# A layer of router, attention and experts: chunk 0's stacks in column halves, tile 0's turned products earlier, and a new order in the second router

## The chip, the cores and the metric

The kernel runs on one core of a Trainium2 chip, in one launch. The metric is the time of one execution on the device in microseconds (us); lower is better. The engines are called PE (TensorE, matrix products), DVE (VectorE), ACT (ScalarE), POOL (GpSimd) and SP (SyncE, which here only issues DMAs). PEld is PE's loading of weights. They run side by side, each through its own list of instructions in order, and wait for one another at semaphores.

## The reference, cut to what matters

```python
x = x + 0.5 * moe(layernorm(x))          # router: softmax(x @ Wr), one expert of 8 (the last is none)
x = x + block(layernorm(x))              # attention with a window of 125, then a feed-forward part
x = x + 0.5 * moe(layernorm(x))

def moe(x):
    probs = softmax(x @ Wr); p, ind = top_1(probs)
    out = 2.0 * p * sum_j (swiglu(x, Wu[j], Wg[j], Wd[j]) * (ind == j))     # j = 0..6
    return out + swiglu(x, Wu_s, Wg_s, Wd_s)                                # the shared expert

def block(x):
    h = layernorm(x) * w + b;  Q, K, V = h @ wq.T, h @ wk.T, h @ wv.T       # 16 heads of 8
    Q, K = Q * cos + rotate_half(Q) * sin, K * cos + rotate_half(K) * sin
    s = Q @ K.T / sqrt(8) + mask            # query t sees keys t-124 .. t
    ...
```

There are 2048 tokens of 128 numbers; the hidden width is 512.

## The kernel before

The program has four stages, one after another: `moe` with tag m1, `attention`, `ffn`, and `moe` with tag m2. The tokens are 16 tiles of 128 (NT), in 4 chunks of 4 tiles (CH). Within a stage every engine has a function of its own that writes out its order of work.

**The start of attention.** Q and K of a chunk are projected (`proj`, four products of 128x512, the second and fourth for the turned halves), multiplied with the rotary tables on DVE, and split into three bf16 parts. For chunk 0 the split is made by DVE and ACT (`sum0`, `rest0`, `last0`, `cast`), for the later chunks by POOL (`split_part`, five steps for each of q and k). The parts are then copied by DMAs of SP into two stacks, `qs` and `ks`, in which six products of parts (PRODUCTS) lie in different partitions, so that one product over the stack gives the score in nearly full precision. A stack takes six DMAs of 128 KB. For chunk 0 `first_stacks` (L1007 and on) issues each DMA as soon as its part is ready: q's six, then k's six, each counted by `s_stack`. While they run, PE does two `pe_down` of the shared expert and then `keep_busy`, nine products whose results nobody reads (BUSY_STACK). PE's first scores wait for both stacks of chunk 0.

**The order in attention.** `attention_timeline` gives each job a due time, sorts them, and every engine walks the sorted list for its own jobs. There are 64 units k (4 for each tile of queries). `scores(k)` on PE makes the scores of 4 heads; DVE takes each head's maximum over the keys (L1266, four for each unit); PE may run ahead of DVE by a limited number of banks, so scores(k) waits for maxima of scores(k-1). When a tile has all its maxima, POOL splits them into bf16 parts (`max_split`, L1087 to L1090), PE turns them (`max_turn`, L1361), ACT copies them (L1124) and SP writes them with two DMAs as extra rows of the q stack (`max_rows`, L1038). Then `mask(k)` (L1421) and `turned(k)` (L1441) make the same scores with queries and keys exchanged, less the maximum, ACT takes the exponential (L1147), and `values(k)` (L1458) multiplies with V. The due time of scores(k) is 2k; of mask and turned 2k + 16 (LAG), of values two more. Tile 0's max_split is due at 9, its max_turn at 10.5, its V product at 14. Projections, turns, max_turn, V and output products share one bank (`pM`, the jobs bank): each waits until the one before it in the list has been read. Between tiles 0 and 1 the list also has chunk 1's turn and projections, and POOL's splits of chunk 1, its `comb(2)` and `norm(2)`.

**The second router.** In `moe` with tag m2 three of the four chunks are already turned (they come from `ffn`). PE begins with the first gate and up product of the shared expert (`pe_up(0)`), the router's logits of chunks 0, 1 and 2 (L632, eight products of 128x8 each), the turn of chunk 3 (L625), and, when ACT has copied it (L364), the logits of chunk 3. Then come pe_up(1), the ranks (L666, L668) after DVE's one-hot table (L473 to L486), pe_up(2) to pe_up(5), and the index product (L676). DVE makes from the ranks each token's slot (L500 to L512), its tile and lane (L513 to L516), and a table of lanes (L527, 16 instructions); between them stand the shared expert's products gate times up (`dve_mult`, L152). pe_up(k) needs the bank that dve_mult(k-2) has read. After the index product come the fetch of token rows by POOL and the experts. The first router, with tag m1, has the same parts, with `keep_busy` of four products (BUSY_ROWS) between its turns and logits.

Of the kernel before, what the change touches and what calls it, by code (L numbers as in the profile page):

```python
# [13 lines left out]
P = 128  # L14
# [3 lines left out]
CH = 4  # L18
# [9 lines left out]
HD = D // HEADS  # L28
# [130 lines left out]
                                 ).then_inc(self.added, 1)  # L159


BUSY_FIRST, BUSY_ROWS, BUSY_STACK = 9, 4, 9
FRONT = 2
FRONT_STEPS = HC * FRONT + 4
EXP_BEHIND = 6
# [27 lines left out]
def moe(nc, C, W, x_sb, z, tag, x_in, x_out):  # L193
# [6 lines left out]
    first = x_in is not None  # L200
# [3 lines left out]
    with ctx:  # L204
# [84 lines left out]
        if not first:  # L289
            combined = sem("combined")  # L290
            s_out = sem("out_stored")
        s_rows = sem("row_of_slot_ready")

        block = ctx.enter_context(nc.Block(no_gpsimd_drain=True))

# [35 lines left out]
        @block.gpsimd  # L331
        def _(pool):
            pool.wait_ge(C.s_const, 16)
            for g in range(NORM_FROM, NCH):
                pool.wait_ge(s_vareps, g - NORM_FROM + 1)
                pool.tensor_tensor(rstd[:, CH * g:CH * g + CH], mv[:, CH * g:CH * g + CH, 1],
                                   C.c[:, Consts.HALF:Consts.HALF + CH], ALU.pow).then_inc(s_rstd, 1)

            def fetch_rows(i):
                if i >= AHEAD:  # L340
                    pool.wait_ge(s_xs[i % AHEAD], fetched_ahead[i % AHEAD] + 16 * (i // AHEAD))
                pool.indirect_dma_start(xs[:, i, :], None, C.h_dram[tag],  # L342
                                        bass.IndirectOffsetOnAxis(fetch[:, i:i + 1], 0)).then_inc(s_xs[i % AHEAD], 16)

            pool.wait_ge(s_stored, 16 * NCH)
            pool.wait_ge(s_fetch, 1)
            for i in range(AHEAD):
                fetch_rows(i)
            pool.wait_ge(s_rows, 1)
            pool.wait_ge(C.s_zeroed[tag], 16)  # L350
            for i in range(NS - LEFT if first else NS):
                scatter_result(pool, C, tag, i)
                if i + AHEAD < NS:
                    fetch_rows(i + AHEAD)
# [82 lines left out]
        def _(dve):  # L437
# [55 lines left out]
            if first:  # L493
# [16 lines left out]
                                      base[:, :].unsqueeze(1).to_broadcast([P, NT, NE]), ALU.add))  # L510
            ch.link(dve.tensor_tensor(at[:, :, :], at[:, :, :], onehot[:, 0:NT, :], ALU.mult))
            ch.link(dve.tensor_reduce(slot[:, :], at[:, :, :], AX.X, ALU.add))  # L512
            ch.link(dve.tensor_copy(put_at[:, :], slot[:, :]))  # L513
            ch.link(dve.tensor_scalar(tile_at[:, :], put_at[:, :], TILE_BITS, None, ALU.bitwise_and))
            dve.tensor_tensor(lane[:, :], put_at[:, :], tile_at[:, :], ALU.subtract).then_inc(s_tile, 1)
# [3 lines left out]
            dve.tensor_tensor(in_tile[:, :, 0, :], hot_tile[:, :, :],  # L519
                              C.c[:, Consts.TILE_NO:Consts.TILE_NO + NT].unsqueeze(2).to_broadcast([P, NT, NS]),  # L520
                              ALU.mult)
            shared.dve_mult(dve, 1 if first else 2)
            ahead = 2 if first else 3
            for t in range(NT):
                if t == NT // 2:
# [16 lines left out]
            def rows_of_slots():  # L542
                ch.link(dve.scalar_tensor_tensor(no_row[:, :], row_id[:, :], 0.0, C.c[:, Consts.NO_ROW:Consts.NO_ROW + NS],
                                                 ALU.is_equal, ALU.mult))
                dve.scalar_tensor_tensor(C.row_of[:, :], row_id[:, :], -float(P), no_row[:, :], ALU.add, ALU.add
                                         ).then_inc(s_rows, 1)

            expert = []

# [63 lines left out]
        def _(pe):  # L613
# [35 lines left out]
            else:  # L649
                shared.pe_up(pe, 0)  # L650
                logits(0)
                logits(1)
                logits(2)
                turn(0)
            if first:
                logits(2)
            logits(3)
            if first:
                pe.wait_ge(C.s_w[1], 16 * 3)
# [101 lines left out]
UNIT = 2  # L761
LAG = 16
RING = 3
VALUES_AFTER = 2
FIRST_LATER = 0

# [22 lines left out]
def attention_timeline():  # L791
# [7 lines left out]
    ev = []  # L799
    for k in range(NK):  # L800
        ev.append((UNIT * k, 0, ("scores", k)))
        ev.append((UNIT * k + LAG, 0.5, ("mask", k)))
        ev.append((UNIT * k + LAG, 1, ("turned", k)))

        ev.append((UNIT * k + LAG + VALUES_AFTER + (FIRST_LATER if k % SPT == 0 else 0), 2, ("values", k)))
    for t in range(NT):
        k = UNIT * SPT * t
        ev.append((k + 9, 0, ("max_split", t)))
        ev.append((k + MAX_AT, 3, ("max_turn", t)))
        ev.append((k + MAX_AT + 0.2, 3, ("max_rows", t)))  # L810
        ev.append((k + V_AT, 1.5, ("v", t)))
        done = k + LAG + VALUES_AFTER + UNIT * SPT
        ev.append((done - 0.9, 3, ("drain", t)))
        for s in range(3):
# [39 lines left out]
def attention(nc, A, C, W, x_sb, z):  # L854
# [3 lines left out]
    with ctx:  # L858
# [61 lines left out]
        s_chunk = sem("chunk_combined")  # L920
        s_sum = sem("sums_ready")
        s_cast = sem("parts_cast")
        s_fill = [sem(f"stack_rows_filled{k}") for k in range(2)]
        s_va = sem("v_ones_set")
        s_full = sem("job_bank_full")
# [28 lines left out]
        def split_part(eng, ch, c, which, i):  # L954
# [3 lines left out]
            if i == 0:  # L958
                eng.wait_ge(s_rope, 4 * c + 2 * which + 2)
                if c >= 1:  # L960
                    eng.wait_ge(s_stack[which], stacked(which, c))
                eng.tensor_tensor(p1, a, b, ALU.add)
            if i == 1:
                ch.link(eng.tensor_tensor(a, a, b, ALU.add))
# [21 lines left out]
        def _(sp):  # L986
# [20 lines left out]
            def first_stacks():  # L1007
                for which in range(2):
                    to = qs[:, 0, :, :] if which == 0 else ks[:, :, 0, :]
                    for part in range(3):  # L1010
# [3 lines left out]
                            sp.wait_ge(s_split[which], 1)  # L1014
                        for m, k in enumerate((Q_PARTS, K_PARTS)[which]):
                            if k == part:
                                sp.dma_start(to[m:P:HD, :, :], split[which][:, k, :]).then_inc(s_stack[which], 16)

            def stack(c, which):
                if c == 0:  # L1020
# [300 lines left out]
        def _(pe):  # L1321
# [57 lines left out]
            def scores(k):  # L1379
                t, b = divmod(k, SPT)  # L1380
                c, j = divmod(t, CH)
                if k % (SPT * CH) == 0:
                    for which in range(2):
                        pe.wait_ge(s_stack[which], stacked(which, c + 1))
                if k == 0:
                    pe.wait_ge(s_fill[0], 16 * 2 * len(SPARE))
                    pe.wait_ge(s_fill[1], 16 * RING * len(SPARE))
                if k >= 1:
# [391 lines left out]
```

## Time and profile before

| what | value |
|---|---|
| time, median of 3 runs | 452.91 us (449.15 to 453.28) |
| time of the profiled execution | 452.43 us |
| its span, first to last instruction | 450.3 us |
| PE busy | 402.7 us, 89% of the span |
| DVE, ACT, POOL busy | 263.0, 214.5, 183.2 us |
| mean granted clock of TensorE | 0.962 |

The span is the time from the first to the last instruction on the core; the time of the execution has some 2 us around it. Times in the trace are counted from the span's start. The granted clock is a share of full speed, 2.4 GHz; 0.5 is 1.2 GHz. Busy time of PE is modelled from the starts of its products, so two rows can overlap a little.

### The profile page before, as it was taken

What the parts mean: (1) busy time and instruction counts of PE and PEld (TensorE: products, weight loads), DVE (VectorE), ACT (ScalarE), POOL (GpSimd) and SP (SyncE); (2) the same over time, 40 slices, a digit from 0 to 9 for tenths busy, and PEclk for the clock granted to TensorE, in tenths of its full rate; (3) what the DMA queues carried; (4) which work ended last, traced back from release to release, by engine and by line L of the source; (5) the groups of instructions that cost most, each with busy time, mean ns of one, the idle gap of its engine ahead of it and who ended that gap; (6) DMA issues with size and microseconds to landing.
All of it is one profiled execution on the core that took longest, in us unless ns stands there. A gap on an engine that the chain in (4) does not pass through costs nothing. (4 is left out here: it accounts for less than half of the span.)

```text
span 450.3 us, 12629 instructions
## 1 busy us (share of the span) xinstructions
PE 402.7 (89%) x4844; PEld 299.2 (66%) x4844; DVE 263.0 (58%) x1088; ACT 214.5 (48%) x475; POOL 183.2 (41%) x241
## 2 busy tenths in 40 slices
PE   4999999998996678888889898869988999999996
PEld 2648999995472245565556666537863669999966
DVE  5693444453784676778677775164747734444525
ACT  1431555553323255667767878754322424555540
POOL 2106277744422940684562012044310422777430
PEclk9999999999996588999999999999988999999999
DMA  8995011211961131032032000000030100112124
GB/s 285 391 325 129 12 52 51 48 30 59 244 162 51 39 110 47 4 99 62 4 84 79 5 5 5 5 1 0 1 94 0 25 23 10 51 50 46 32 74 143
DMA packets 36330, 33.06 MB, mean 73 GB/s; under 512 B 4944, under 2 KB 30544, under 8 KB 36176
## 3 DMA queue, kind: packets, MB, share of 16 engines
q1 hardware_dynamic: 31056, 24.92, 18.7%
q0 software_dynamic: 2816, 5.77, 5.0%
q10 hardware_dynamic: 2400, 1.59, 1.2%
q8 instruction: 38, 0.62, 0.6%
q14 instruction: 20, 0.16, 0.1%
HBM read 17.65 MB, written 8.13 MB: 57 GB/s over the span
## 5 line engine op out<-in xcount | busy, mean ns | idle before, releaser
L1266 DVE CUSTOM_DVE_ANT_0 att_shared_sg<-att_scores,masks 128x188 bf16<-128x188 f32 (+1 forms) x256 | 74.0, 345 | 25.6 <-PE att_scores L1406 21.4
L706 PE MATMUL m_bank<-m_xsT,m_expert_up 128*128 128x128 f32 x704 | 85.6, 275 | 0.0
L706 PEld LDWEIGHTS m_bank<-m_xsT,m_expert_up 128*128 128x128 f32 x704 | 82.0, 192 | 0.0
L1147 ACT ACTIVATE att_shared_aT<-att_turned 128x512 f32<-128x512 f32 (+1 forms) x128 | 67.8, 583 | 25.6 <-PE att_turned L1441 25.1
L179 POOL DMA_INDIRECT m_results<-expert_results,row_of_slot x44 | 49.5, 1126 | 51.7 <-ACT expert_results L412 40.4
L588 DVE TENSOR_TENSOR m_aT<-m_bank,m_sg 128x512 f32<-128x512 f32 x44 | 30.4, 691 | 63.3 <-ACT m_sg L423 63.3
L342 POOL DMA_INDIRECT m_xs<-m_normed_rows,m_fetch x44 | 42.8, 972 | 51.9 <-DVE m_fetch L539 39.1
L718 PE MATMUL m_bank<-m_expert_down,m_aT 128*128 128x128 f32 x352 | 46.7, 276 | 1.0 <-DVE m_aT L588 1.0
L718 PEld LDWEIGHTS m_bank<-m_expert_down,m_aT 128*128 128x128 f32 x352 | 42.8, 192 | 1.4 <-DVE m_aT L588 1.4
L1458 PE MATMUL att_out<-att_shared_aT,att_v_ones 128*16 128x128 f32 x992 | 40.3, 279 | 3.5 <-issue 1.8
L395 ACT ACTIVATE m_xsT<-m_bank 128x128 f32<-128x128 f32 x44 | 12.2, 277 | 61.5 <-PE m_bank L695 61.5
L145 ACT ACTIVATE m_sg<-m_bank 128x512 f32<-128x512 f32 x24 | 14.3, 596 | 37.3 <-PE m_bank L127 36.6
L1458 PEld LDWEIGHTS att_out<-att_shared_aT,att_v_ones 128*16 128x16 f32 x992 | 22.0, 96 | 14.9 <-issue 6.3
L126 PE MATMUL m_bank<-moe_hT,Wg_s 128*128 128x512 f32 x48 | 26.4, 633 | 2.8 <-DVE m_shared_aT L152 1.8
L152 DVE TENSOR_TENSOR m_shared_aT<-m_bank,m_sg 128x512 f32<-128x512 f32 x24 | 16.4, 686 | 19.3 <-ACT m_sg L145 19.3
L423 ACT ACTIVATE m_sg<-m_bank 128x512 f32<-128x512 f32 x44 | 25.9, 589 | 3.5 <-PE m_bank L706 3.5
L405 ACT ACTIVATE m_expert_down<-Wd 128x512 f32 x44 | 27.4, 623 | 0.0
L1406 PE MATMUL att_scores<-att_k_stack,att_q_stack 64*64 64x188 bf16 (+1 forms) x480 | 22.7, 266 | 4.1 <-DVE att_mx L1266 4.0
L127 PE MATMUL m_bank<-moe_hT,Wu_s 128*128 128x512 f32 x48 | 25.4, 612 | 0.0
L1441 PEld LDWEIGHTS att_turned<-att_q_stack,att_k_stack 64*64 64x64 bf16 x992 | 20.9, 111 | 3.3 <-issue 0.2
L137 PEld LDWEIGHTS m_bank<-Wd_s,m_shared_aT 128*128 128x128 f32 x192 | 22.0, 192 | 1.4 <-issue 1.4
L1421 PE MATMUL att_turned<-masks,identb 64*64 64x376 bf16 (+1 forms) x256 | 22.5, 341 | 0.2 <-ACT att_shared_aT L1147 0.2
(199 smaller groups left out, 686.3 us busy)
## 6 DMA issues: line engine op xcount, KB each, us to landing
att_q_stack<-att_split SPq DMA_DIRECT2D x24, 128.0 KB
att_k_stack<-att_split SPq DMA_DIRECT2D x24, 128.0 KB
m_results<-zeros SPq DMA_DIRECT2D x2, 1024.0 KB, 15.4
z_rows<-m_results SPq DMA_DIRECT2D x8, 256.0 KB, 4.0
Wg<-L_ffn_Wg SPq DMA_DIRECT2D x1, 1792.0 KB, 9.3
Wu<-L_ffn_Wu SPq DMA_DIRECT2D x1, 1792.0 KB, 15.1
x_rows<-L_attn_x SPq DMA_DIRECT2D x4, 256.0 KB, 5.0
m_normed_rows<-h_rows ACTq DMA_DIRECT2D x4, 256.0 KB, 10.1
```

The lines of the kernel that those rows point to most:

```text
L126: pe.matmul(self.pG[k % n], self.W.Wgs[:, P * j:P * j + P], self.hT[:, self.rows(c)], start=True, stop=True)
L127: pe.matmul(self.pU[k % n], self.W.Wus[:, P * j:P * j + P], self.hT[:, self.rows(c)], start=True, stop=True).then_inc(self.up_done, 1)
L179: pool.indirect_dma_start(C.y_dram[tag], bass.IndirectOffsetOnAxis(C.row_of[:, i:i + 1], 0), C.ys[:, i % 4, :], None).then_inc(C.y_stored[ ...
L342: pool.indirect_dma_start(xs[:, i, :], None, C.h_dram[tag], bass.IndirectOffsetOnAxis(fetch[:, i:i + 1], 0)).then_inc(s_xs[i % AHEAD], 16)
L405: act.activation(wdn[:, i % 2, :], W.Wd[:, bass.ds(expert[i] * HID, HID)], ACT.Copy).then_inc(e_wdn, 1)
L423: act.activation(sg[:, i % 2, :], pG[i % 2][:, :], ACT.Silu).then_inc(e_silu, 1)
L588: dve.tensor_tensor(aT[:, i % 2, :, :], pU[i % 2][:, :].rearrange("p (c r) -> p c r", r=P), sg[:, i % 2, :].rearrange("p (c r) -> p c r", ...
L706: last = pe.matmul(bank_of[i % 2][:, P * c:P * c + P], wup[:, i % 2, k, P * c:P * c + P], xsT[:, i % 2, :], start=True, stop=True)
L718: last = pe.matmul(pY[i % 2][:, 0:P], aT[:, i % 2, c, :], wdn[:, i % 2, P * c:P * c + P], start=c == 0, stop=c == HC - 1)
L1147: act.activation(dst, src, ACT.Exp).then_inc(s_exp, 1)
L1266: dve.tensor_tensor_reduce(junk[:, n % 4, keys], pS[bank % 3][:, i, keys], table, 1.0, -3e38, ALU.add, ALU.max, mx[:, t % 4, col:col + 1]) ...
L1458: last = pe.matmul(pO[32 * g:32 * g + 2 * HD, P * b:P * b + P], va[:, (t - s) % 3, 4 * b + g, :], pt[:, (2 * k + r) % 4, i, s, :], start=s ...
```

## The change

Three things are changed.

1. `first_stacks` issues each of chunk 0's twelve DMAs for columns 0 to 255 only (FIRST_COLS, tiles 0 and 1), counted by a new semaphore `s_first`, and after them twelve more for columns 256 to 511, counted by `s_stack`. Scores(0) waits for `s_first`, scores(8) (tile 2) for `s_stack`. The first split step of chunk 1 waits for both. To keep the number of semaphores, `s_rows` is dropped and its signal counted in `s_eid`.
2. Tile 0's mask and turned are due at 12.5, 15.4, 18.3 and 21.2 instead of 16, 18, 20 and 22, values two later, max_split(0) at 7.2 instead of 9, max_turn(0) at 8.7 instead of 10.5, V of tile 0 at 11.5 instead of 14. In PE's list max_turn(0) now stands ahead of scores(5), turned(0) between scores(6) and scores(7), values(0) and turned(1) ahead of scores(8), turned(2) after scores(9), turned(3) after scores(10). In POOL's list max_split(0) stands ahead of the last two split steps of q.
3. In the second router two `keep_busy` products stand between the logits of chunks 0 and 1, the logits of chunk 2 come after the turn of chunk 3, and dve_mult(2) moves from behind `in_tile` to ahead of `put_at`.

```diff
-BUSY_FIRST, BUSY_ROWS, BUSY_STACK = 9, 4, 9
+BUSY_FIRST, BUSY_ROWS, BUSY_STACK, BUSY_LOGITS = 9, 4, 9, 2
...
             ch.link(dve.tensor_reduce(slot[:, :], at[:, :, :], AX.X, ALU.add))
+            if not first:
+                shared.dve_mult(dve, 2)
             ch.link(dve.tensor_copy(put_at[:, :], slot[:, :]))
...
-            shared.dve_mult(dve, 1 if first else 2)
+            if first:
+                shared.dve_mult(dve, 1)
             ahead = 2 if first else 3
...
                 shared.pe_up(pe, 0)
                 logits(0)
+                keep_busy(pe, C, pY[0][:, :], BUSY_LOGITS)
                 logits(1)
-                logits(2)
                 turn(0)
-            if first:
-                logits(2)
+            logits(2)
             logits(3)
...
+FIRST_COLS = 2 * P
 VALUES_AFTER = 2
-FIRST_LATER = 0
+TURNED_FIRST = (12.5, 15.4, 18.3, 21.2)
+MAX_FIRST, V_FIRST = 8.7, 11.5
...
-        ev.append((UNIT * k + LAG, 0.5, ("mask", k)))
-        ev.append((UNIT * k + LAG, 1, ("turned", k)))
+        at = TURNED_FIRST[k] if k < SPT else UNIT * k + LAG
+        ev.append((at, 0.5, ("mask", k)))
+        ev.append((at, 1, ("turned", k)))
...
                 if c >= 1:
                     eng.wait_ge(s_stack[which], stacked(which, c))
+                if c == 1:
+                    eng.wait_ge(s_first, 16 * 2 * PRODUCTS)
...
-                                sp.dma_start(to[m:P:HD, :, :], split[which][:, k, :]).then_inc(s_stack[which], 16)
+                                sp.dma_start(to[m:P:HD, :, 0:FIRST_COLS], split[which][:, k, 0:FIRST_COLS]
+                                             ).then_inc(s_first, 16)
+                for which in range(2):
+                    to = qs[:, 0, :, :] if which == 0 else ks[:, :, 0, :]
+                    for m, k in enumerate((Q_PARTS, K_PARTS)[which]):
+                        sp.dma_start(to[m:P:HD, :, FIRST_COLS:], split[which][:, k, FIRST_COLS:]
+                                     ).then_inc(s_stack[which], 16)
...
-                if k % (SPT * CH) == 0:
+                if k == SPT * FIRST_COLS // P or (c and k % (SPT * CH) == 0):
                     for which in range(2):
                         pe.wait_ge(s_stack[which], stacked(which, c + 1))
                 if k == 0:
+                    pe.wait_ge(s_first, 16 * 2 * PRODUCTS)
                     pe.wait_ge(s_fill[0], 16 * 2 * len(SPARE))
```

## Rows read from the trace of the kernel before

**Rows 1.** The page: busy time by engine, and the clock in 40 slices.

```profile
PE 402.7 (89%) x4844; PEld 299.2 (66%) x4844; DVE 263.0 (58%) x1088; ACT 214.5 (48%) x475; POOL 183.2 (41%) x241
...
PEclk9999999999996588999999999999988999999999
```

**Rows 2.** Windows at attention's start: busy us by engine, clock, DMA share.

```profile
134.00:136.00 2.00, 0.04 (x4) 0.07 (x8) 0.38 (x1) 0.00 (x0) 0.00 (x0) 1.00 0.47 133
138.00:160.00 22.00, 16.53 (x140) 6.15 (x144) 13.17 (x79) 6.22 (x16) 15.58 (x20) 0.50 0.16 49
```

**Rows 3.** Timeline of PE: start us, us, operation, idle before and its releaser.

```profile
135.96 0.31 PE L1401 MATMUL att_scores<-att_k_stack,att_q_stack 64*64 64x128 bf16 x8 [1.98 <-issue]
...
137.78 2.07 PE L1350 MATMUL att_jobs<-moe_hT,att_paired_weights 128*128 128x512 f32 x2 [0.93 <-ACT moe_hT L1110]
...
151.83 0.30 PE L1361 MATMUL att_jobs<-identb,att_mx_parts 128*48 128x128 bf16 x1
152.68 0.53 PE L1406 MATMUL att_scores<-att_k_stack,att_q_stack 64*64 64x188 bf16 x8 [0.55 <-DVE att_mx L1266]
...
156.05 0.42 PE L1441 MATMUL att_turned<-att_q_stack,att_k_stack 64*64 64x128 bf16 x8
...
167.30 0.22 PE L1361 MATMUL att_jobs<-identb,att_mx_parts 128*48 128x128 bf16 x1 [2.09 <-POOL att_mx_parts L1090]
```

**Rows 4.** SP's queue: timeline, then three lines' issues (ns min/median/max).

```profile
130.18 3.85 SPq L1017 DMA_DIRECT2D att_k_stack<-att_split  x6
...
L1017 SPq DMA_DIRECT2D att_k_stack<-att_split x6: 597/606/612, 130.2 to 133.4; - x6
...
L1038 SPq DMA_DIRECT2D att_q_stack<-att_mx_rows x32: 697/699/907, 152.5 to 282.0; - x32
...
L992 SPq DMA_DIRECT2D att_rotary<-sin_table x4: 424/432/435, 112.9 to 168.1; - x4
```

**Rows 5.** Timeline of POOL: chunk 1's first split, comb's end, last part of max_split(2).

```profile
143.58 1.26 POOL L962 TENSOR_TENSOR att_split<-att_rope 128x512 bf16<-128x512 f32 x1 [9.68 <-DVE att_rope L1232]
...
158.73 1.27 POOL L1076 TENSOR_TENSOR x_rows<-x_rows,z_rows 128x512 f32<-128x512 f32 x1
...
166.93 0.22 POOL L1090 TENSOR_TENSOR att_mx_parts<-att_mx_rest,att_mx_parts 128x16 bf16<-128x16 f32 x1
```

**Rows 6.** Timeline of DVE: the rotary product that frees the jobs bank.

```profile
149.72 0.69 DVE L1232 SCALAR_TENSOR_TENSOR att_rope<-att_jobs,att_rotary 128x512 f32<-128x512 f32 x1 [2.22 <-PE att_jobs L1350]
```

**Rows 7.** Windows at the second router, columns as in rows 2.

```profile
334.00:336.00 2.00, 1.39 (x13) 1.15 (x12) 0.83 (x2) 0.57 (x1) 0.00 (x0) 0.84 0.44 133
...
342.00:344.00 2.00, 2.00 (x17) 1.22 (x16) 1.63 (x6) 0.20 (x1) 0.00 (x0) 0.95 0.00 0
```

**Rows 8.** Timeline of PE in the second router.

```profile
332.16 2.74 PE L632 MATMUL m_bank<-Wr,moe_hT 128*128 128x8 f32 x24
...
336.08 1.87 PE L632 MATMUL m_bank<-Wr,moe_hT 128*128 128x8 f32 x8 [0.69 <-ACT moe_hT L364]
...
341.47 1.04 PE L668 MATMUL m_bank<-m_onehot,ones 128*128 128x128 bf16 x16
...
347.63 1.12 PE L126 MATMUL m_bank<-moe_hT,Wg_s 128*128 128x512 f32 x2 [1.58 <-DVE m_shared_aT L152]
...
351.35 0.56 PE L676 MATMUL m_bank<-m_in_tile,m_hot_lane 128*128 128x44 bf16 x16
```

**Rows 9.** Timeline of DVE in the second router.

```profile
333.12 1.11 DVE L459 TENSOR_SCALAR h_rows<-x_rows,m_mv,m_rstd 128x128 f32<-128x128 f32 x4 [1.19 <-POOL m_rstd L336]
...
337.99 0.29 DVE L473 TENSOR_REDUCE m_top<-m_bank 128x16 f32<-128x128 f32 x1 [3.16 <-PE m_bank L632]
...
342.84 0.15 DVE L500 COPY m_tiles<-m_bank 128x8 f32<-128x8 f32 x1
```

**Rows 10.** Timeline of PE in the first router: filler, turn, logits.

```profile
15.75 1.02 PE L96 MATMUL m_bank<-masks,identb 128*128 128x512 bf16 x4
...
17.05 1.91 PE L632 MATMUL m_bank<-Wr,moe_hT 128*128 128x8 f32 x16
```

More of the change, by code:

```diff
@@ L291, in moe @@
             s_out = sem("out_stored")
-        s_rows = sem("row_of_slot_ready")
         block = ctx.enter_context(nc.Block(no_gpsimd_drain=True))
@@ L348, in _ @@
                 fetch_rows(i)
-            pool.wait_ge(s_rows, 1)
+            pool.wait_ge(s_eid, 2)
             pool.wait_ge(C.s_zeroed[tag], 16)
@@ L545, in rows_of_slots @@
                 dve.scalar_tensor_tensor(C.row_of[:, :], row_id[:, :], -float(P), no_row[:, :], ALU.add, ALU.add
-                                         ).then_inc(s_rows, 1)
+                                         ).then_inc(s_eid, 1)
             expert = []
@@ L801, in attention_timeline @@
         ev.append((UNIT * k, 0, ("scores", k)))
-        ev.append((UNIT * k + LAG, 0.5, ("mask", k)))
-        ev.append((UNIT * k + LAG, 1, ("turned", k)))
-        ev.append((UNIT * k + LAG + VALUES_AFTER + (FIRST_LATER if k % SPT == 0 else 0), 2, ("values", k)))
+        at = TURNED_FIRST[k] if k < SPT else UNIT * k + LAG
+        ev.append((at, 0.5, ("mask", k)))
+        ev.append((at, 1, ("turned", k)))
+        ev.append((at + VALUES_AFTER, 2, ("values", k)))
     for t in range(NT):
         k = UNIT * SPT * t
[L808 to L811, printed above, removed]
+        at = k + MAX_AT if t else MAX_FIRST
+        ev.append((at - 1.5, 0, ("max_split", t)))
+        ev.append((at, 3, ("max_turn", t)))
+        ev.append((at + 0.2, 3, ("max_rows", t)))
+        ev.append((k + V_AT if t else V_FIRST, 1.5, ("v", t)))
         done = k + LAG + VALUES_AFTER + UNIT * SPT
@@ L922, in attention @@
         s_cast = sem("parts_cast")
+        s_first = sem("first_columns_stacked")
         s_fill = [sem(f"stack_rows_filled{k}") for k in range(2)]
```

## The prediction

> **What bounds the kernel now.** I read the page first: PE is busy for 89% of the span, so a gap or a slow stretch of PE is what to look for, and the line PEclk has two dips, one before the middle of the span and one late [rows 1]. The windows by 2 us give them their places. Where attention begins, PE is empty at 134 to 136 us, and the granted clock is 0.50 from 138 to 160 us, that is 1.2 GHz where 1.00 is 2.4 [rows 2]. In the second router the clock falls in 334 to 336 and is back at 342 [rows 7]. The change touches these two places.
>
> At the first place the timeline of PE shows it empty for 1.98 us, from the end of the filler at 133.98, and the first scores start at 135.96, released by nothing that the profile names [rows 3]. The queue of SP names it: the last stack DMA is issued until 134.03 (130.18 + 3.85) and lands some 1.9 us later [rows 4]. Behind that, PE is not what sets the pace. At 167.30 PE has been empty for 2.09 us, and max_turn(2) was released by POOL [rows 3]. POOL's own timeline is full from 143.58 to 160.00: ten split steps of both stacks of chunk 1 (about 12.1 us), two max_splits (1.0 each), one comb (2.3), then DVE's statistics, norm(2), and max_split(2), which ends at 167.15 [rows 5]. This chain starts when DVE has the second rotary product of chunk 1. So PE has 2 us of slack in this stretch, POOL none.
>
> At the second place everything is one chain through PE and DVE, up to the index product at 351.35, from which PE runs on without a real gap to the end (between the stalls named here). In it: 24 logits at 0.107 us, a turn, 8 logits at half clock (1.87), the gate and up products of pe_up(1) at half clock (from 337.95 to the ranks at 341.5), the slot arithmetic on DVE from 342.84, and a stall of 1.58 us in front of 347.63, where pe_up(4) waits for DVE's product dve_mult(2) [rows 8, 9].
>
> The sum is made against the profiled execution: 452.43 us, of which the span is 450.3 and 2.1 lies around it. That is 0.5 under the median shown (452.91).
>
> **The change part by part.**
> *Stacks in halves.* Twelve DMAs become 24. What a DMA costs SP is not its bytes: 128 KB take 0.60 us, the 6 KB of a max row 0.70, the 256 KB of a table 0.43 [rows 4]. A half of 64 KB lies between: at 0.43 the last first half would be issued 2.3 us sooner, and the filler's end (133.98) would cap the gain at 2.0 us; at 0.70 it would be 1.2 us later. The nearest row is the same pattern with twice the columns, so I take 0.60, no change of the issue, and only the landing of the last one shorter: half of some 0.6 us of moving, so 0.3 us. Scores(0) starts at about 135.66: **-0.3** (ends -2.0 and +1.2). The Trainium skill (DMA: Bandwidth & Descriptors, Anatomy of one DMA) gives a transfer a fixed part and bytes over 436 GB/s, measured for GpSimd's queue; by it the halves would save 0.15 us.
>
> The twelve second halves occupy SP for 12 x 0.64 = 7.7 us, to 141.8, landed by 143.7. Behind them in SP's queue stand the tables for chunk 2 (needed after 170) and max_rows(0) (not before 150). POOL's split (1,0,0) needs only the q half, landed near 139.5, and starts at 143.58; split (1,1,0) starts at 150.59; scores(8) needs both at 155. All covered: 0.
>
> *Tile 0's turned products earlier.* Nothing is added or taken out of PE; mask, turned and values of four units move from behind scores 8 to 11 to between 6 and 11. Max_split(0) goes ahead of two split steps, so max_turn(0) is no longer held by scores 5; it waits for the jobs bank, which DVE frees near 150.4 (149.72 + 0.69) [rows 6]: at 150.1 rather than 151.83. From there to turned(0) the old path (copy, two row DMAs, landing) takes at most the 4.2 us from 151.83 to 156.05 [rows 3], and the mask ahead of turned(0) filled the last 0.4 of them; I take 3.8, so the rows are there at 153.9. PE reaches turned(0) at about 153.1 (scores(6) at 152.68 less 0.3, 0.3 for its issue, 0.4 for the mask), so it stands up to 0.8 us with scores(7) behind it, and DVE stands for that. POOL's max_split(1) needs the maxima of scores(7): then they are ready at 156.4, and POOL comes free at 156.3 (156.6 less 0.3). POOL's chain is not moved, neither up nor down: PE's gain in idle time before 157 goes into its slack of 2.1 us. **0** at equal clock (ends -0.6, if DVE reaches the statistics as comb(2) ends, and +1.5, if the rows land late).
>
> *Clock of this stretch.* PE's empty time stays 1.7 us, so I expect the fall near 137 again. If it did not fall, the two first projections would take 1.12 us each, as a product of this shape does at full clock [rows 8], and not 2.07 [rows 3], with turn and copy some 2.3 us before POOL's start, and that goes through whole: -2.3.
>
> *Router.* The two fillers cost 0.43 us (0.21 each, as four in the first router take 15.75 to 16.61 [rows 10]). They lie ahead of turn(0), whose rows DVE has ready at 334.2 [rows 9]: turn(0) now comes after 332.33 + 0.86 + 0.43 + 0.86 = 334.48, before it came at 334.90. So it is 0.4 earlier and the fillers are free; logits(2) runs under ACT's copy, where PE was empty for 0.69 us [rows 8]. Logits(3) end at 336.7 at full clock; before, 337.95. Then at full clock: DVE's one-hot chain (2.06 us, as before [rows 9]) ends at 338.8; pe_up(1) ends at 338.4 (1.72 us where it took 3.6); ranks 338.9 to 339.5 (before 341.5 to 342.4); the slot arithmetic starts at 339.7 for 342.84: **-3.1**. Dve_mult(2) then stands in it at +0.6 and is missing further down: pe_up(4) no longer stalls at 347.63, but pe_up(5) and the index product wait for dve_mult(3), and the sum of DVE's work ahead of that is the same [rows 9]. So this edit alone gives 0.1; PE's stall moves from before pe_up(4) to before pe_up(5). The index product comes 3.2 us earlier if the clock holds, and the rest of the kernel with it.
>
> The clock decides. Before, from 332.33 to 337.95 PE had little but logits, and it fell at 335.4 (0.84 over 334 to 336) [rows 7]. The first router, with 0.86 us of filler between its groups, shows no dip in the clock line through 16 logits after a turn (1.9 us) [rows 1, 10]. Here only 0.43 us of filler stand in the thin stretch, with 3.1 us of logits and turn behind them. I expect a fall in part of the executions, and later than before: at 336.3 the logits end at 337.1 and pe_up(1), at half, at 340.7, 0.8 us before its old end of 341.6; at 337.0 1.6 us remain, at 337.5 2.1. Middle of these: **-1.6**.
>
> *s_rows merged into s_eid*: the same instruction signals; 0.
>
> **Sum:** -0.3 + 0 - 1.6 = -1.9: 452.43 - 1.9 = 450.5 us.
>
> **The rivals.**
> A. *The router's clock holds*: -3.2 - 0.3 gives 448.9. For it: the first router. Against it: half its filler. The Trainium skill (TensorE: Matmul & The Clock Gate, Part 4: PE-mode transpose) says transposes do not count as busy for the gate; by that, turn(0) does not help, and the fall is likelier. No row here separates a turn from logits, and my chances do not use it.
> B. *Both clocks hold* (or the half DMAs are issued faster, so that PE's gap closes): -3.2 - 0.3 - 2.3 gives 446.6. For it: the ends of the DMA price. Against it: issue times that do not follow bytes.
> C. *Only the stacks' landing*: the clock falls at 335.4 as before, logits 2 and 3 and pe_up(1) stay at half, DVE's chain is the same length: 452.1.
> D. *Slower: the row wait takes POOL along.* Turned(0) now stands ahead of scores(7). If its row DMAs land later than 153.9, PE waits, DVE gets no scores(7), max_split(1) starts late, and with it comb(2), norm(2) and everything from 167.30. It decides from the point where scores(7)'s maxima come after 156.3, which my sum already touches. With 1.5 us more, and a router as in C: 452.43 - 0.3 + 1.5 = 453.6. For it: POOL has no slack there. Against it: the path is at most 4.2 us long in the trace.
>
> **How the numbers follow.** Chances: forecast 0.42, A 0.28, B 0.11, C 0.11, D 0.08. The range reaches to B and to D: 446.9 to 453.4. A change of 1% (4.5 us, about what a measurement tells here) is 448.4: B whole, a good half of A by the spread of the runs (449.15 to 453.28) and little of the forecast give 0.29 for faster; slower by 1% (457.4) lies beyond D: 0.03; same 0.68.
>
> **What would show it.** Right: SP's stack DMAs still at 0.60 us each, the last first half issued until about 134; scores(0) near 135.7; the clock at half again by 138; max_turn(0) near 150 and turned(0) near 154 with DVE waiting for PE before scores(7); POOL full from 143.3 to 159.7 and PE empty before max_turn(2) as before; in the router pe_up(4) without a stall and one before pe_up(5); the index product 1 to 3 us earlier. Wrong: half DMAs at 0.3 to 0.4 us, scores(0) at 134; a clock of 1.00 across 138 to 150; a POOL gap ahead of max_split(1); the index product where it was.

## The result, and the profile after

| kernel | median, us | fastest to slowest of the runs compared | ratio to before, 95% interval |
|---|---|---|---|
| before | 452.75 | 449.15 to 455.2 (20 runs) | |
| changed | 450.16 | 447.25 to 454.11 (20 runs) | 0.9936 (0.9914 to 0.9957) |

The change takes 0.64%, or 2.9 us. The forecast was 450.5, within 1% of before. The profiled execution of the changed kernel took 448.23 us, 1.9 under its own median, and lies nearer to case B than to the median: 4.2 less than the profiled one of before. Keep that in mind while reading it. A second profile of the same kernel (after_again) stands among the experiments.

The page of the changed kernel, two of its lines:

```profile
PE 399.0 (89%) x4846; PEld 298.0 (67%) x4846; DVE 262.9 (59%) x1088; ACT 214.8 (48%) x475; POOL 183.4 (41%) x241
...
PEclk9999999999999767999999999989999999999999
```

PE's busy time is 3.7 us shorter [rows 1] with two fillers more in it. The first dip now begins one slice later, in the 14th (145 us on) where it was the 13th; the late one (two slices from 326 us on before) is gone. A new small one is in the 27th, 290 to 301 us. The windows of the changed kernel say so in numbers; columns as in [rows 2]:

```profile
134.00:148.00 14.00, 7.89 (x66) 2.90 (x63) 8.75 (x50) 4.12 (x10) 6.50 (x11) 1.00 0.35 104
150.00:160.00 10.00, 8.15 (x143) 4.24 (x139) 6.76 (x45) 3.18 (x10) 7.45 (x10) 0.50 0.35 98
164.00:172.00 8.00, 6.72 (x95) 4.60 (x99) 3.33 (x20) 2.98 (x7) 1.21 (x6) 0.50 0.23 69
328.00:348.00 20.00, 17.25 (x102) 10.08 (x100) 14.45 (x62) 6.57 (x11) 1.01 (x1) 1.00 0.18 54
```

The clock is full over 134 to 148, where it was 0.50 from 138 on [rows 2], falls only at about 150, and comes back at 160 for a short time. From 328 to 348, the whole router, it never falls [rows 7].

SP's queue of the changed kernel:

```profile
130.38 3.80 SPq L1025 DMA_DIRECT2D att_k_stack<-att_split  x6
134.23 3.81 SPq L1030 DMA_DIRECT2D att_q_stack<-att_split  x6
138.08 3.81 SPq L1030 DMA_DIRECT2D att_k_stack<-att_split  x6
143.38 0.34 SPq L1000 DMA_DIRECT2D att_rotary<-cos_table  x1
```

Six halves take 3.8 us, as six whole ones did: some 0.64 us each with the gaps, and the last first half is issued until 134.18, where the last whole one was until 134.03 [rows 4]. The forecast's choice (the issue does not follow the bytes) is what the row shows. The second halves are out by 141.89, and the rotary table behind them leaves at 143.38, long before its use.

PE at the start of attention in the changed kernel:

```profile
135.73 0.31 PE L1416 MATMUL att_scores<-att_k_stack,att_q_stack 64*64 64x128 bf16 x8 [1.24 <-issue]
...
137.55 1.12 PE L1364 MATMUL att_jobs<-moe_hT,att_paired_weights 128*128 128x512 f32 x2 [0.93 <-ACT moe_hT L1124]
...
146.38 0.24 PE L1375 MATMUL att_jobs<-identb,att_mx_parts 128*48 128x128 bf16 x1 [0.56 <-DVEq L1249]
...
149.80 0.42 PE L1456 MATMUL att_turned<-att_q_stack,att_k_stack 64*64 64x128 bf16 x8 [0.86 <-DMA att_q_stack<-att_mx_rows]
...
164.60 0.27 PE L1375 MATMUL att_jobs<-identb,att_mx_parts 128*48 128x128 bf16 x1 [1.91 <-POOL att_mx_parts L1104]
```

Scores(0) start 1.55 us after the end of the last issue where it was 1.93 (135.96 less 134.03): 0.4 for the shorter landing, 0.3 forecast. That holds in every profile without added fillers in attention: 1.53 to 1.56 in the eight with halves, 1.93 to 1.95 in the four with whole stacks. Max_turn(0) comes at 146.38, and turned(0) stands 0.86 us for the row DMA, forecast up to 0.8. The first projection takes 1.12 and not 2.07 [rows 3]. POOL in the same stretch, its first split, its comb and the last part of max_split(2):

```profile
141.45 1.26 POOL L970 TENSOR_TENSOR att_split<-att_rope 128x512 bf16<-128x512 f32 x1 [7.04 <-DVE att_rope L1246]
...
156.63 1.27 POOL L1090 TENSOR_TENSOR x_rows<-x_rows,z_rows 128x512 f32<-128x512 f32 x1
...
164.23 0.22 POOL L1104 TENSOR_TENSOR att_mx_parts<-att_mx_rest,att_mx_parts 128x16 bf16<-128x16 f32 x1
```

POOL starts 2.1 us earlier than in [rows 5] and ends max_split(2) 2.7 earlier, at 164.45; it is still what PE waits for, 1.91 us at 164.60. But the clock is at half from 164 to 172, as the windows show, and proj(2,0) is only 1.15 us earlier than before (175.50 against 176.65).

PE in the second router of the changed kernel:

```profile
331.84 0.59 PE L96 MATMUL m_bank<-masks,identb 128*128 128x512 bf16 x2
...
333.64 1.91 PE L634 MATMUL m_bank<-Wr,moe_hT 128*128 128x8 f32 x16
...
337.70 0.23 PE L667 MATMUL m_bank<-m_onehot,before 128*128 128x136 bf16 x1 [0.33 <-DVE m_onehot L485]
...
341.94 1.12 PE L126 MATMUL m_bank<-moe_hT,Wg_s 128*128 128x512 f32 x2
...
345.33 1.12 PE L126 MATMUL m_bank<-moe_hT,Wg_s 128*128 128x512 f32 x2 [1.41 <-DVE m_shared_aT L152]
...
347.16 0.56 PE L677 MATMUL m_bank<-m_in_tile,m_hot_lane 128*128 128x44 bf16 x16
```

The logits after the turn (16 in one row, 1.91) are all at full clock, the ranks wait 0.33 us for the one-hot table, pe_up(4) at 341.94 has no stall, and pe_up(5) at 345.33 has one of 1.41, as forecast. From pe_up(0) at 329.24 to the index product at 347.16 are 17.92 us, against 20.98 before (330.37 to 351.35 in [rows 8]): -3.06. From the index product to the end both take the same, 98.9. So the 4.2 us of this pair of profiles are 1.1 up to the router and 3.1 in it.

### The profile page after: what moved, and what is told of

Read it like the earlier page. It is cut to its first block and busy times, and to the rows that moved or that the text cites. A ratio compares the mean times of both kernels' runs of the same rounds, so it can differ in the third digit from the quotient of the medians.

```text
span 446.1 us, 12647 instructions
## 1 busy us (share of the span) xinstructions
PE 399.0 (89%) x4846; PEld 298.0 (67%) x4846; DVE 262.9 (59%) x1088; ACT 214.8 (48%) x475; POOL 183.4 (41%) x241
## 5 line engine op out<-in xcount | busy, mean ns | idle before, releaser
L1473 PE MATMUL att_out<-att_shared_aT,att_v_ones 128*16 128x128 f32 x992 | 41.2, 284 | 4.8 <-issue 2.0
L126 PE MATMUL m_bank<-moe_hT,Wg_s 128*128 128x512 f32 x48 | 25.5, 613 | 2.6 <-DVE m_shared_aT L152 1.6
L1421 PE MATMUL att_scores<-att_k_stack,att_q_stack 64*64 64x188 bf16 (+1 forms) x480 | 23.1, 266 | 2.4 <-DVE att_mx L1280 2.4
L127 PE MATMUL m_bank<-moe_hT,Wu_s 128*128 128x512 f32 x48 | 24.5, 592 | 0.0
L1456 PE MATMUL att_turned<-att_q_stack,att_k_stack 64*64 64x128 bf16 x992 | 22.7, 209 | 0.9 <-DMA att_q_stack<-att_mx_rows 0.9
```

The costliest lines, as they stand in the source:

```text
L126: pe.matmul(self.pG[k % n], self.W.Wgs[:, P * j:P * j + P], self.hT[:, self.rows(c)], start=True, stop=True)
L127: pe.matmul(self.pU[k % n], self.W.Wus[:, P * j:P * j + P], self.hT[:, self.rows(c)], start=True, stop=True).then_inc(self.up_done, 1)
L1456: last = pe.matmul(banks[r][HALF * g:HALF * g + HALF, i, s, span], keys[:, at:at + HALF], qs[rows, c % 2, SH * b + i, P * j + span.start:P ...
L1473: last = pe.matmul(pO[32 * g:32 * g + 2 * HD, P * b:P * b + P], va[:, (t - s) % 3, 4 * b + g, :], pt[:, (2 * k + r) % 4, i, s, :], start=s ...
```

## The experiments

All ratios are to the kernel before, run beside it on the same chip, with 95% intervals. There were three such series, each on another chip: router_only, attention_only, no_fillers and mult_back; old_order, whole_stacks, clock_held and clock_held_after; the last four. No kernel leaves work out; fillers are products that nobody reads. "Router length" is from pe_up(0) to the index product in the profile of the run: one execution each, while the ratios come from 6 to 12, and the profiled one need not be typical: router_only's (452.47) is the slowest of its six, attention_only's (455.88) the slowest of its twelve, and no_fillers' (452.90) is 2.6 over its median. "R" is the router part (fillers, order of logits, dve_mult), "H" the halves, "O" tile 0's order.

**Parts alone.** Router_only puts change 3 on the kernel before; attention_only takes it out of the changed kernel, so it has changes 1 and 2. The diff of attention_only against the changed kernel (router_only has the lines with a minus, on the kernel before):

```diff
-            if not first:
-                shared.dve_mult(dve, 2)
             ch.link(dve.tensor_copy(put_at[:, :], slot[:, :]))
...
-            if first:
-                shared.dve_mult(dve, 1)
+            shared.dve_mult(dve, 1 if first else 2)
...
-                keep_busy(pe, C, pY[0][:, :], BUSY_LOGITS)
                 logits(1)
+                logits(2)
                 turn(0)
-            logits(2)
+            if first:
+                logits(2)
```

> The kernel before with the router's three edits alone (two fillers, logits of chunk 2 after the turn, dve_mult(2) ahead of put_at). My theory (the router gives most, through its clock): 1.5 to 3 us under before; in the profile the index product 17.9 us after pe_up(0) starts where the clock holds (21.0 before), the stall before pe_up(5). Rival (the attention part carries the gain): within 0.5 us of before.

> The changed kernel with the router as before: stacks in halves and tile 0's order alone. My theory: 0.4 us less from the landing and up to 2 us more in those executions whose clock holds through chunk 1's projections, so 0.3 to 1 us under before in the median; the index product 21 us after pe_up(0). Rival (attention carries the gain): 2 us or more under before.

Router_only: 0.9906 (0.9869 to 0.9943), 448.48 us. Attention_only: 1.0025 (0.9998 to 1.0052), 453.86 us. The router part gives 4 us and more than the whole change; the attention part gives nothing back and rather costs 1 us. Both differ from the sum's terms. The router of router_only, PE:

```profile
336.67 1.91 PE L635 MATMUL m_bank<-Wr,moe_hT 128*128 128x8 f32 x16
338.43 1.48 PE L126 MATMUL m_bank<-moe_hT,Wg_s 128*128 128x512 f32 x2
339.70 1.91 PE L127 MATMUL m_bank<-moe_hT,Wu_s 128*128 128x512 f32 x2
...
349.57 1.13 PE L126 MATMUL m_bank<-moe_hT,Wg_s 128*128 128x512 f32 x2 [1.41 <-DVE m_shared_aT L152]
```

Here the clock falls all the same, after the logits: the gate product of pe_up(1) takes 1.48 and the up product 1.91 instead of 1.1, and the router length is 19.13. The same place in attention_only, with the old router:

```profile
332.02 1.10 PE L126 MATMUL m_bank<-moe_hT,Wg_s 128*128 128x512 f32 x2 [1.00 <-PEq L1497]
...
349.58 1.78 PE L126 MATMUL m_bank<-moe_hT,Wg_s 128*128 128x512 f32 x2 [1.92 <-DVE m_shared_aT L152]
...
354.81 0.56 PE L675 MATMUL m_bank<-m_in_tile,m_hot_lane 128*128 128x44 bf16 x16
```

From 332.02 to 354.81, 22.79 us. The stall before pe_up(4) is 1.92 us where it was 1.58 [rows 8], and behind it the gate product takes 1.78 instead of 1.12: the clock falls a second time. So the old router has a dearer form than the profiled execution of before showed. In attention the clock of attention_only stays at half over the whole of this window, where before had it full from about 161 to 168:

```profile
140.00:172.00 32.00, 25.57 (x322) 12.49 (x323) 20.92 (x132) 9.68 (x24) 18.89 (x28) 0.50 0.33 95
```

**Within the router part.** No_fillers sets BUSY_LOGITS to 0; mult_back moves dve_mult(2) back.

```diff
-BUSY_FIRST, BUSY_ROWS, BUSY_STACK, BUSY_LOGITS = 9, 4, 9, 2
+BUSY_FIRST, BUSY_ROWS, BUSY_STACK, BUSY_LOGITS = 9, 4, 9, 0
```

> The changed kernel without the two fillers; the order of logits and turn and dve_mult(2) stay. My theory: the clock falls in the router as before, the index product 20.3 to 21 us after pe_up(0), the time 1.5 to 2.5 us over the changed kernel. Rival (the order of the logits and the place of dve_mult(2) give the router's gain, the fillers nothing): as fast as the changed kernel, index product at 18 us.

> The changed kernel with dve_mult(2) back behind in_tile. My theory: within 0.3 us of the changed kernel; the stall of PE goes back to before pe_up(4), about as long as the one before pe_up(5), and the index product stays within 0.2 us of 17.9 us after pe_up(0) where the clock holds. Rival (the moved product removes a stall of 1.6 us): 1 to 1.6 us over the changed kernel.

No_fillers: 0.9956 (0.9919 to 0.9993), router length 20.78. Mult_back: 0.9947 (0.991 to 0.9983), router length 17.91, its stall of 1.42 back in front of pe_up(4). PE of no_fillers:

```profile
335.46 2.99 PE L634 MATMUL m_bank<-Wr,moe_hT 128*128 128x8 f32 x16
...
350.02 1.13 PE L126 MATMUL m_bank<-moe_hT,Wg_s 128*128 128x512 f32 x2 [1.41 <-DVE m_shared_aT L152]
```

Sixteen logits take 2.99 us where the changed kernel takes 1.91, so the clock falls among them; the stall before pe_up(5) is 1.41 again. The router length is what was expected, the time is not: no 1.5 to 2.5 us over the changed kernel. Without fillers the profile loses most of the gain, but the median keeps 3 of 4 us over attention_only (0.9956 against 1.0025). One profile isn't the median, and what the fillers are worth by themselves (0.9956 against 0.9936, some 1 us) is not separated by the intervals. So inside the router part it stays open how much is the fillers and how much the new order of logits and turn. The place of dve_mult(2) is worth nothing that shows, 0.1 forecast: only the stall's place follows it.

**Within the attention part, with the new router.** Old_order is the changed kernel with tile 0's old due times (R and H); whole_stacks is the changed kernel with whole stack DMAs (R and O).

```diff
-TURNED_FIRST = (12.5, 15.4, 18.3, 21.2)
-MAX_FIRST, V_FIRST = 8.7, 11.5
+TURNED_FIRST = (16, 18, 20, 22)
+MAX_FIRST, V_FIRST = 10.5, 14
```

```diff
-                                sp.dma_start(to[m:P:HD, :, 0:FIRST_COLS], split[which][:, k, 0:FIRST_COLS]
-                                             ).then_inc(s_first, 16)
...
+                                sp.dma_start(to[m:P:HD, :, :], split[which][:, k, :]).then_inc(s_stack[which], 16)
```

> The changed kernel with tile 0's mask, turned, values, max and V back at their old due times: stacks in halves and the router alone. The run with the attention part alone came out 1 us over before, and its clock stayed at half until 172 where before has it back at 161. Theory (tile 0's new order thins out PE's work at 156 to 161, so full speed comes back later): 1 to 1.5 us under the changed kernel, about 448.5, and in the profile full clock again by 162 if it fell near 137. Rival (the 24 DMAs cost the microsecond): no faster than the changed kernel.

> The changed kernel with chunk 0's stacks in whole DMAs again: router and tile 0's order alone. Theory (the order costs, the halves give 0.4 us): 0.4 us over the changed kernel, scores(0) 1.9 us after the last stack DMA is issued, and the order's long half clock stays. Rival (the halves cost): 1 us under the changed kernel.

Old_order: 0.9875 (0.984 to 0.9909), from six runs. Whole_stacks: 0.9968 (0.9937 to 0.9998). By these two the new order looks like a cost and the halves like a gain. SP's queue of whole_stacks shows the landing by itself:

```profile
130.79 3.90 SPq L1022 DMA_DIRECT2D att_k_stack<-att_split  x6
```

Issued until 134.69, scores(0) at 136.62: 1.93 us, as before.

**Without the router part.** To see whether that holds with the old router too, order_alone (O) and halves_alone (H), by the same edits on attention_only; and the changed kernel and old_order again, since 0.9875 was surprising.

> The kernel before with tile 0's new order alone: whole stacks, old router. Theory from the runs so far (the order costs, against my forecast of nothing): 2 to 2.5 us over before. Rival (the order costs nothing, and the differences between the eight runs were the scatter of the clock): within 0.8 us of before.

> The kernel before with the stacks in halves alone: old order, old router. Theory (halves are worth their landing, 0.4 us, and a little clock): 0.4 to 1.4 us under before; the last first half issued as late as before, scores(0) 1.5 us after it rather than 1.9. Rival (24 DMAs cost): at or over before.

> The changed kernel again, beside the next one on the same chip: 0.9936 of before within 0.004. Its profile is one more sample of where the clock falls: in the router index product 17.9 us after pe_up(0) if it holds, 19 or more if not.

> Router and halves with tile 0's old order, again. Theory (the order costs): 1.5 to 3 us under the changed kernel in the same call. Rival (scatter): within 1 us of it.

Order_alone: 1.0062 (1.0025 to 1.0099). Halves_alone: 1.0019 (0.9985 to 1.0053), so the gain of 0.4 to 1.4 us that was expected does not show. The changed kernel again: 0.994 (0.9901 to 0.9979). Old_order again: 0.996 (0.993 to 0.999). It was expected 1.5 to 3 us under the changed kernel and came out 0.9 us over it, run beside it, so here the theory that the order costs missed. The result doesn't overlap with its own first one either: a ratio carries more from one series of runs to another than its interval says. I take 0.9923 for it and 0.9937 for the changed kernel, in each case both results weighted by their intervals. With that the table of all eight combinations is full:

| | neither | H | O | H and O |
|---|---|---|---|---|
| old router | 1 | 1.0019 | 1.0062 | 1.0025 |
| R | 0.9906 | 0.9923 | 0.9968 | 0.9937 |

Each part's effect is the mean over the four pairs that differ in it alone: R (-0.0094, -0.0096, -0.0094, -0.0088) -0.0093, or -4.2 us; O (0.0062, 0.0006, 0.0062, 0.0014) +0.0036, or +1.6 us; H (0.0019, -0.0037, 0.0017, -0.0031) -0.0008, or -0.4 us. With half-widths of some 0.0035 for a cell, such a mean is known to about 0.0025 (square root of 8, over 4, times 0.0035), 1.1 us, and worse by what old_order showed: with its first result alone O would be +2.2 us, with its second alone +1.2. R is sure, O is more likely a cost than not but its size is open, H alone is not told from nothing.

What the new order costs in attention is seen in the profiles. PE of the changed kernel in its second profile (after_again), where the clock is at half as it was before:

```profile
153.40 0.42 PE L1456 MATMUL att_turned<-att_q_stack,att_k_stack 64*64 64x128 bf16 x8 [0.37 <-DMA att_q_stack<-att_mx_rows]
...
154.73 0.63 PE L1473 MATMUL att_out<-att_shared_aT,att_v_ones 128*16 128x128 f32 x8 [0.59 <-ACT att_shared_aT L1161]
...
156.95 0.63 PE L1473 MATMUL att_out<-att_shared_aT,att_v_ones 128*16 128x128 f32 x8 [0.50 <-ACT att_shared_aT L1161]
```

Turned(0) waits 0.37 us for the rows. Then values(0) waits 0.59 and values(1) 0.50 for ACT's exponential, and in PE's list values(0) now stands ahead of scores(8) and values(1) ahead of scores(9). DVE waits for those scores, here for scores(8); the second line is the longest such wait of halves_alone, with the old order:

```profile
156.56 0.35 DVE L1280 CUSTOM_DVE_ANT_0 att_shared_sg<-att_scores,masks 128x188 bf16<-128x188 f32 x1 [1.13 <-PE att_scores L1421]
...
157.19 0.35 DVE L1278 CUSTOM_DVE_ANT_0 att_shared_sg<-att_scores,masks 128x188 bf16<-128x188 f32 x1 [1.00 <-PE att_scores L1419]
```

So DVE waits for scores in either order; what counts is the sum. In after_again it is 0.36 (scores(7), behind the wait for the rows), 1.13 and 0.40, in halves_alone 0.20 and 1.00: 0.69 us more. All of DVE's idle time from POOL's first split to the statistics is 5.0 to 5.1 us in the five profiles with the old order and 5.7 to 5.8 in the six with the new order and the clock at half. DVE's statistics for POOL's norm(2) come behind these scores. POOL of after_again, its first split and its norm(2):

```profile
142.98 1.26 POOL L970 TENSOR_TENSOR att_split<-att_rope 128x512 bf16<-128x512 f32 x1 [8.55 <-DVE att_rope L1246]
...
163.43 1.02 POOL L1070 TENSOR_TENSOR att_both_rstds<-att_both_variances,att_minus_half 128x4 f32<-128x4 f32 x1 [4.03 <-DVE att_both_variances L1226]
```

The same two lines of halves_alone, with the old order:

```profile
141.28 1.26 POOL L968 TENSOR_TENSOR att_split<-att_rope 128x512 bf16<-128x512 f32 x1 [7.05 <-DVE att_rope L1244]
...
161.07 1.02 POOL L1068 TENSOR_TENSOR att_both_rstds<-att_both_variances,att_minus_half 128x4 f32<-128x4 f32 x1 [3.38 <-DVE att_both_variances L1224]
```

POOL stands 4.03 us before norm(2) with the new order, 3.38 with the old. That repeats: 3.37 or 3.38 in all five profiles with the old order (before, router_only, old_order twice, halves_alone), 3.87 to 4.05 in all six with the new order and the clock at half. From POOL's first split to max_turn(2) are 23.7 us in each of the five and 24.2 to 24.5 in the six. Where the clock was full to 150 or beyond the wait is 2.77 in either order (the first profile of after, clock_held, clock_held_after), and the chain 23.1 to 23.2. There DVE has time to spare: in the first profile of the changed kernel its statistics wait for POOL's comb(2):

```profile
157.94 0.48 DVE L1202 BATCH_NORM_STATS2 att_stats<-x_rows 128x6 f32<-128x128 f32 x2 [0.22 <-POOL x_rows L1090]
```

So the new order costs 0.5 to 0.75 us on the chain of POOL when the clock is at half there, and under 0.1 when it isn't.

The clock adds to this. Windows of order_alone and of halves_alone, where it fell at the same place, about 142:

```profile
138.00:142.00 4.00, 2.68 (x20) 0.83 (x20) 2.32 (x10) 2.97 (x8) 0.14 (x1) 1.00 0.21 77
144.00:170.00 26.00, 20.77 (x287) 10.46 (x289) 16.58 (x104) 8.91 (x21) 16.73 (x27) 0.50 0.28 80
```

```profile
142.00:158.00 16.00, 12.19 (x124) 5.05 (x124) 10.62 (x67) 3.70 (x9) 14.85 (x20) 0.50 0.30 89
160.00:164.00 4.00, 2.00 (x77) 1.22 (x68) 3.67 (x26) 2.66 (x5) 2.60 (x5) 1.00 0.63 177
```

Both had it full to about 142, but the old order has it back by 160, and the new one is at half to 170. In the five profiles with the old order it is back at 158 to 161; in five of the six with the new order at half clock it is back only at 170 to 172. From scores(0) to proj(2,0) are 39.8 us in order_alone against 38.9 in halves_alone. Where the fall comes at 137 to 139 this total does not tell the orders apart (40.7 to 42.6 with the old, 41.3 to 41.8 with the new), since the old order's later falls differ much.

**Holding the clock in attention.** Clock_held is router_only with BUSY_STACK 16 and two fillers ahead of scores(1) to scores(8); clock_held_after is the same on the changed kernel, ahead of scores(1) to scores(6).

```diff
+BUSY_FIRST, BUSY_ROWS, BUSY_STACK, BUSY_LOGITS = 9, 4, 16, 2
+BUSY_SCORES, FILLED = 2, 8
...
+                if 1 <= k <= FILLED:
+                    keep_busy(pe, C, flat_bank(pT[0]), BUSY_SCORES)
```

> The kernel before with the router part, seven more fillers while the stacks land and two fillers ahead of each of scores(1) to scores(8). Theory (POOL's chain sets the pace there and starts with two projections that run at half clock): the clock holds at 1.00 to 150, projections 1.12 us each, POOL's first split near 141.5, max_turn(2) near 165, and the time 1.5 to 2.5 us under the run with the router part alone, 446.5. Rival (DVE's maxima set the pace, and fillers stand in PE's way): max_turn(2) at 167 as before or later, the time as the router part alone or up to 1 us more.

> The changed kernel with seven more fillers while the first columns land and two ahead of each of scores(1) to scores(6). Theory: the clock holds to 150 and over tile 0's turned products, 2 to 3 us under the changed kernel, about 447.5. Rival (fillers in PE's way): no faster than the changed kernel.

Clock_held: 0.9924 (0.9893 to 0.9954). Clock_held_after: 0.9892 (0.9856 to 0.9927), 448.42 us. PE of clock_held and two of its windows:

```profile
137.95 1.12 PE L1353 MATMUL att_jobs<-moe_hT,att_paired_weights 128*128 128x512 f32 x2 [0.93 <-ACT moe_hT L1113]
...
164.95 0.27 PE L1364 MATMUL att_jobs<-identb,att_mx_parts 128*48 128x128 bf16 x1 [2.16 <-POOL att_mx_parts L1093]
```

```profile
134.00:150.00 16.00, 12.06 (x91) 4.36 (x88) 9.61 (x55) 4.12 (x10) 8.10 (x12) 1.00 0.16 52
292.00:304.00 12.00, 9.84 (x26) 4.54 (x23) 7.35 (x18) 5.58 (x8) 5.60 (x6) 0.72 0.00 1
```

The fillers hold the clock to 150, the projection takes 1.12, and max_turn(2) comes at 164.95, 2.2 us earlier than in router_only (167.16), as the term of -2.3 had it. The whole is no faster than router_only (0.9906), though: the clock is at half from 165 to 175, and in the feed-forward part, at 292 to 304, it is 0.72, where profiles without these fillers have 0.86, or 1.00 in two of them. Both kernels with these fillers have 0.72 there; that the fillers cause it is not shown. Clock_held_after is some 2 us under the changed kernel, which ran in other series, with intervals that overlap and from six runs. Its median is the lowest measured, but by 0.01 us only: old_order, beside it, had 448.43 and the lower ratio.

## Why the prediction was right, and where its terms were not

The total was right (450.5, measured 450.2), but by the table two of its terms were wrong and partly cancelled: -4.2 in the router where it had -1.6, and some +1.6 for the order where it had 0. That the total lies within 0.3 us is luck. The change itself was forecast at -1.9 and measured at -2.9; the rest comes from starting at an execution 0.3 under the median of before, and from medians that differ by 2.6 where the ratio says 2.9.

**Stacks in halves, -0.3.** Right in mechanism and size: issue some 0.64 us per half, landing 1.55 instead of 1.93, so -0.4. The table's -0.4 agrees, but its width of 1.1 would allow nothing as well. By the page of the Trainium skill cited in the prediction (DMA: Bandwidth & Descriptors, Anatomy of one DMA) the estimate would be 0.15; the measurement decides for 0.4.

**Tile 0's order, 0.** This step failed. Its times were good (in after_again max_turn(0) at 149.92 and turned(0) at 153.40, forecast 150.1 and 153.9). It counted turned(0)'s wait for its rows (0.8 forecast, 0.86 and 0.37 measured) and stopped at scores(7). The waits that count most are one step further: values(0) and values(1) for ACT's exponential, 0.59 and 0.50, ahead of scores(8) and later ones. The sentence "PE's gain in idle time before 157 goes into its slack" missed that DVE's statistics, and with them norm(2), stand behind the scores which those waits delay. Rival D named the chain that is hit, but by late rows, which have only the smaller part in it (DVE's 0.36 before scores(7)), and 1.5 us; the profiles show 0.5 to 0.75 at half clock, and the runs 1.6 with at least 1.1 to either side. That the rest is the later return of the clock is argued from the windows, not shown by a run. Another place is open too: with the old router, both profiles with the new order have the second fall of the clock (router lengths 22.79 and 22.81), both with the old order have not (20.98 and 21.17). Four profiles don't tell that from chance.

**Clock of attention's stretch.** Expected to fall near 137 again, since PE's empty time would stay 1.7 us. The clock fell there in eight of the twelve profiles without added fillers in attention (before among them), in three at 142 (all of the last series), and in the first profile of the changed kernel only at 150. The empty time ahead of scores(0) was 1.24 us in that profile, because the fillers ended later (134.49), and it doesn't decide: with 1.19 in after_again and 1.21 in attention_only the clock fell at 138. Why it held once is open. The size of the term (-2.3 up to max_turn(2)) was right, by clock_held; that it goes through whole was not: proj(2,0) kept 1.15 of 2.7 us in the changed kernel's profile, since another fall follows.

**Router, -1.6.** Right in mechanism, mis-sized. Two things were too careful. "A fall in part of the executions", priced as the middle of the cases, was 2 of 9 profiles with the fillers (19.13 and 20.61; the others 17.92, rival A's case). And the sum took one profiled execution of before for the kernel before: the four profiles with the old router have 20.98, 21.17, 22.79 and 22.81, two with the second fall. Means of 18.35 and 21.94 give -3.6, near the table's -4.2, though the profiles are single executions and not typical ones. The single steps came true: ranks 0.33 after the products, pe_up(4) without a stall, one of 1.41 before pe_up(5), dve_mult(2) alone worth nothing that shows.

**Rivals.** A is what the router did in most profiles; B is the first profile of the changed kernel. C is refuted by router_only. D's sign was right for one part, not for the whole. The range (446.9 to 453.4) stops 0.3 short of B's time and 0.2 short of D's, though it is said to reach to both. And in the price of the halves, twelve issues at 0.43 instead of 0.60 would save 2.0 us and not 2.3; nothing rested on it, since the filler's end capped the gain at 2.0.

## What to carry to other kernels

When a job with a wait is moved ahead of others in one engine's list, follow not only its own wait but those of every job that moves with it, down to the last engine that reads what is queued behind them. Where the clock can fall, take several profiles before pricing a stretch: one execution here hid a form that is 1.8 us dearer. A change of several parts that comes out as forecast can still hold a part that costs: here the router part alone, 0.9906, was not slower than all three together, as far as six runs tell.

## What the runs showed of the hardware that was not expected

A second fall of the clock can come behind a stall: with the old router the gate product of pe_up(4) took 1.78 and 1.69 us after stalls of 1.92 and 1.94, and 1.12 and 1.13 after 1.58 and 1.80. Behind the stalls of 1.41 with the new router it took 1.12 or 1.13 each time.

The issue of a DMA on SP costs the same for 64 KB as for 128 KB of the same pattern (some 0.64 us with the gap), so cutting a transfer in two doubles its cost in the queue and shortens only the landing, by 0.4 us here.

Where the clock falls is not fixed for a kernel: the changed one had it at half from 150 in one profile and from 138 in the other. The fall of the second router's clock came and went between kernels that differ only in attention, and between two profiles of one kernel: old_order had a router length of 17.92 and then of 20.61.
